# A third token block projected in the opening, and gate/up weights cast in one group only

**Profiler page.** The page is one execution under the profiler, slowest core; times in us unless marked ns, Lnnn a source line. Parts: engine busy times, 40 slices in busy tenths (PEclk is TensorE's granted clock), DMA queues, the critical chain, the costliest instruction groups (busy, mean ns, idle before and its releaser), DMA issues.

```text
span 1490.3 us, 26884 instructions; the slowest of 8 cores (1467.2 to 1490.3 us)
## 1 busy us (share of the span) xinstructions
PE 1388.1 (93%) x7252; PEld 618.4 (41%) x7394; DVE 941.7 (63%) x1584; ACT 776.8 (52%) x2437; POOL 796.2 (53%) x1320
## 2 busy tenths in 40 slices
PE   4885879799989999999999999999999999999998
PEld 2442333234434434444444444444444444444443
DVE  4764757568756566777766656666666566666321
ACT  4322646456645555555556655666656555665300
POOL 3663657667655555666646654444466544444411
PEclk9997989899999999999999999999999999999999
DMA  9989999999998989999998954344789553332633
GB/s 245 191 132 184 164 138 134 144 148 166 171 256 216 262 192 163 179 187 180 201 307 228 237 124 114 92 107 100 188 231 214 161 119 91 97 100 65 194 113 132
DMA packets 311383, 248.34 MB, mean 167 GB/s; under 512 B 214465, under 2 KB 271810, under 8 KB 311234
## 3 DMA queue, kind: packets, MB, share of 16 engines
q1 hardware_dynamic: 261664, 196.79, 56.2%
q0 software_dynamic: 48080, 47.98, 24.6%
q10 hardware_dynamic: 1490, 1.84, 0.4%
HBM read 213.19 MB, written 45.68 MB: 174 GB/s over the span
## 4 chain that ended last, share of the span: by engine, by line
PE 76%; DMA 9%; SPq 4%; DVE 3%; issue 3%; ACT 2%; POOL 2%; DVEq 0%; POOLq 0%; ACTq 0%
PE ps L790 37%; PE ps L807 21%; PE ps L821 7%; PE ps L712 5%; PE ps L754 4%; DMA wgu<-wgu_i 3%; PE ps L773 2%; DMA scr_q<-eo 2%; DMA w_pair<-wqk 2%; SPq L479 1%; DMA dT<-d_sb 1%; SPq L529 1%; POOL eo L622 1%; DVE negm L912 1%; DMA xrow<-x_attn 1%
## 5 line engine op out<-in xcount | busy, mean ns | idle before, releaser
L790 PE MATMUL ps<-xn_fm,wgu 128*128 128x512 bf16 x2998 | 679.1, 381 | 22.4 <-DMA wgu<-wgu_i 8.1
L1050 ACT ACTIVATE p_sb<-ps,negm 128x256 bf16<-128x256 f32 x1024 | 473.5, 474 | 400.6 <-DVE negm L912 397.8
L631 POOL TENSOR_SCALAR p_sb<-p_sb,rz 128x256 bf16<-128x256 bf16 x512 | 252.7, 494 | 479.8 <-DVE rz L917 479.2
L790 PEld LDWEIGHTS ps<-xn_fm,wgu 128*128 128x128 bf16 x3072 | 292.3, 98 | 385.9 <-issue 52.4
L912 DVE TENSOR_REDUCE negm<-ps 128x4 f32<-128x1024 f32 x256 | 312.0, 1219 | 137.5 <-PE ps L754 137.0
L807 PE MATMUL ps<-h_sb,wd_sb 128*128 128x512 bf16 x1500 | 342.0, 380 | 3.6 <-issue 2.5
L633 POOL TENSOR_SCALAR p_sb<-p_sb,rz,lamt 128x256 bf16<-128x256 bf16 x512 | 286.3, 559 | 0.0
L1038 ACT ACTIVATE th<-ps,zbias 128x512 f32<-128x512 f32 x256 | 175.9, 687 | 206.8 <-PE ps L807 105.6
L807 PEld LDWEIGHTS ps<-h_sb,wd_sb 128*128 128x128 bf16 x1536 | 147.8, 98 | 185.8 <-issue 12.9
L930 DVE SCALAR_TENSOR_TENSOR hu<-th,ps 128x512 bf16<-128x512 f32 x192 | 131.4, 684 | 136.0 <-ACT th L1038 133.6
L1050 ACT ACTIVATION_READ_ACCUMULATOR p_sb<-ps,negm 128x1 f32 x1024 | 209.2, 204 | 0.0
(11 more groups left out here) (63 smaller groups left out, 682.7 us busy)
## 6 DMA issues: line engine op xcount, KB each, us to landing
wd_sb<-scr_wd SPq DMA_DIRECT2D x46, 768.0 KB, 5.7
wgu<-wgu_i POOLq DMA_DIRECT2D x48, 512.0 KB, 9.9
wgu<-scr_gu SPq DMA_DIRECT2D x48, 512.0 KB, 3.7
xrow<-x_ffn SPq DMA_DIRECT2D x32, 512.0 KB, 6.3
xt<-x_res SPq DMA_DIRECT2D x64, 256.0 KB, 4.4
out<-xt SPq DMA_DIRECT2D x64, 256.0 KB, 3.5
scr_gu<-wgu SPq DMA_DIRECT2D x24, 512.0 KB, 7.3
scr_q<-eo SPq DMA_DIRECT2D x36, 256.0 KB, 6.2
```

Source lines behind the costliest of these rows:

```text
L631: e.tensor_scalar(p_sb[r][:, h, 0, :], p_sb[r][:, h, 0, :], rz[:, r, 2 * h:2 * h + 1], CY, ALU.mult, ALU.mult)
L790: ins = e.matmul(ring_bank(RB[b][0]), wgu[x][:, 8 * up + k, :], xn_fm[:, k, 512 * half:512 * half + 512], start=(k == 0), stop=(k == 7))
L1050: ins = e.activation(p_sb[u % 4][:, h, p, :], score_ps(u)[:, h, p, :], AF.Exp, bias=negm[:, u % 4, i:i + 1], scale=1.0, accum_out=zs[:, u ...
```

**Timings so far.**

| | before |
|---|---|
| time, median of 3 (lowest to highest) | 1499.73 us (1494.01 to 1504.09) |
| time of the profiled execution | 1491.83 us |
| its span, slowest core (all cores) | 1490.3 us (1467.2 to 1490.3) |
| TensorE busy | 1388.1 us, 93% |
| VectorE, ScalarE, GpSimd busy | 63%, 52%, 53% |
| mean granted TensorE clock of the cores | 0.981 to 0.990 |
| HBM read, written | 213.19 MB, 45.68 MB |

**Task.**

```python
xn = _layernorm(x)
q1 = (x @ Wq1)...; q2, k1, k2, v likewise; q1, k1 = _rope(q1, k1, sin, cos); ...
a = a1 - lam * a2                       # two softmax attentions in windows of 256, step 128
s = a.reshape(...)[:, :Lx] @ Wout + bout
gate = einsum('bsd,hd->bsh', xn, w_gate / 127)
up   = einsum('bsd,hd->bsh', xn, w_up / 127)
ffn  = einsum('bsh,dh->bsd', silu(gate) * up, w_down / 127)
x = x + s * silu(ffn)
```

**Change tried.** Token block 2 is now projected in the opening with the resident pairs: block 1 follows block 0 by two steps (three before) and block 2 by seven, in 16 steps (12 before). Its normalised rows (four row tiles) are transposed by TensorE in the opening, and its rows and its angle table lie where the output weights `wo_sb` come later. Only block 3 is still projected inside a group, in group two. The gate/up tiles are cast from int32 in group one alone, stored as bf16 there, and loaded from scratch in groups two, three and four. The beats of attention units, row tiles and weight loads are set anew, and the first weight pair is loaded in one piece instead of four.

```diff
--- before.py
+++ after.py
@@ -32,22 +32,23 @@
 def _beats():
 
     out, gs, ds = [], [], []
-    for n in range(12):
-        if 0 <= n - 3:
-            out += [("P", 1, JORD[n - 3], 0), ("P", 1, JORD[n - 3], 1)]
+    for n in range(16):
         if n < 9:
             out += [("P", 0, JORD[n], 0), ("P", 0, JORD[n], 1), ("S", 0, JORD[n], 0)]
-    out += [("V", 0, 0, 0), ("W", 0, 0, 0), ("V", 1, 0, 0)]
+        for blk, lag in ((1, 2), (2, 7)):
+            if 0 <= n - lag < 9:
+                out += [("P", blk, JORD[n - lag], 0), ("P", blk, JORD[n - lag], 1)]
+    out += [("V", 0, 0, 0), ("W", 0, 0, 0), ("V", 1, 0, 0), ("V", 2, 0, 0)]
     for g in range(4):
         gs.append(len(out))
         for m in range(24):
             for h in range(2):
                 out += [("G", g, m, h), ("U", g, m, h)]
-            if g < 2 and m % 2 == 0 and 4 <= m <= 20:
+            if g == 1 and m % 2 == 0 and 4 <= m <= 20:
                 j = JORD[(m - 4) // 2]
-                out += [("P", g + 2, j, 0), ("P", g + 2, j, 1)]
-            if g < 2 and m == 5:
-                out.append(("V", g + 2, 0, 0))
+                out += [("P", 3, j, 0), ("P", 3, j, 1)]
+            if g == 1 and m == 5:
+                out.append(("V", 3, 0, 0))
         ds.append(len(out))
         for h in range(2):
             for i in range(8):
@@ -62,15 +63,15 @@
 NU = 256
 NQD = NU // 4
 RL, RA, RT = 3, 6, 7
-LV = lambda q: 17 if q < 16 else 13
+LV = lambda q: 17 if q < 12 else 13
 
 
 def ub(u):
     if u < 64:
-        return GS[0] - 4 + 2 * u
+        return 58 + (31 * u) // 16
     if u < 128:
-        return GS[0] + 130 + (11 * (u - 64)) // 4
-    return GS[0] + 306 + (5 * (u - 128)) // 2
+        return 183 + (27 * (u - 64)) // 10
+    return 356 + (5 * (u - 128)) // 2
 
 
 U_AT, S_AT = {}, {}
@@ -142,11 +143,11 @@
 
 def _rows():
 
-    seq, at = [("A", i) for i in range(9)] + [("F", i) for i in range(8)], [None] * 17
+    seq, at = [("A", i) for i in range(13)] + [("F", i) for i in range(8)], [None] * 21
     for g in range(3):
-        if g < 2:
+        if g == 1:
             for i in range(4):
-                seq.append(("A", 9 + 4 * g + i))
+                seq.append(("A", 13 + i))
                 at.append(GS[g] - 8 + 4 * i)
         for i in range(8):
             seq.append(("F", 8 * (g + 1) + i))
@@ -156,9 +157,9 @@
 
 ROWS, ROW_AT = _rows()
 SEQ_OF = {r: s for s, r in enumerate(ROWS)}
-NI = 17
-STAT_INIT = {5: 0, 6: 1, 7: 3, 8: 5, 9: 9, 10: 12, 11: 15, 12: 18, 13: 21, 14: 24, 15: 27, 16: 30}
-LOAD_INIT = {9: 0, 10: 3, 11: 5, 12: 7, 13: 9, 14: 11, 15: 15, 16: 18}
+NI = 21
+STAT_INIT = dict(zip(range(5, NI), (0, 1, 3, 5, 11, 15, 19, 23, 27, 30, 33, 36, 39, 42, 45, 48)))
+LOAD_INIT = {s: STAT_INIT[s] - 7 for s in range(9, NI)}
 LOAD_AT, STAT_AT, NORM_AT, TR_AT = {}, {}, {}, {}
 for _s in range(5, NR):
     if _s < NI:
@@ -196,7 +197,7 @@
     for b, bt in enumerate(BEATS):
         if bt[0] in ("G", "U"):
             key = ("gu", bt[1], bt[2])
-        elif bt[0] == "P" and bt[1] >= 2:
+        elif bt[0] == "P" and bt[1] >= 3:
             key = ("p", bt[1], bt[2])
         else:
             continue
@@ -207,12 +208,12 @@
     rows = []
     for t, key in enumerate(tiles):
         x = t % 4
-        cast = key[0] == "p" or key[1] < 2
+        cast = key[0] == "p" or key[1] < 1
         if cast:
             casts[x] += 1
         else:
             loads[x] += 1
-        keep = key[0] == "gu" and key[1] == 1
+        keep = key[0] == "gu" and key[1] == 0
         if keep:
             stores[x] += 1
         rows.append((key, x, cast, (casts if cast else loads)[x], keep, stores[x], found[key][0], found[key][1]))
@@ -346,12 +347,16 @@
         gg = [sb(f"gg{i}", [128, 512], F32) for i in range(2)]
         prod = sb("prod", [128, 512], F32)
         xt = [sb(f"xt{i}", [128, 512], F32) for i in range(3)]
-        xna = sb("xna", [128, 8, 512], BF16, over=o_z)
+        xna1 = sb("xna1", [128, 8, 512], BF16, over=o_z)
         tab_sb = sb("tab_sb", [128, 3, 512], F32, over=o_z + 8192)
         r_e = [sb(f"r_e{i}", [128, 2, 512], BF16, over=o_z + 14336 + 2048 * i) for i in range(2)]
         r_o = [sb(f"r_o{i}", [128, 2, 512], BF16, over=o_z + 18432 + 2048 * i) for i in range(2)]
         eo = [sb(f"eo{i}", [128, 2, 512], BF16, over=o_z + 22528 + 2048 * i) for i in range(3)]
+        o_wo = at[0]
         wo_sb = sb("wo_sb", [128, 8, 8, 128], BF16)
+        xna2 = sb("xna2", [128, 8, 512], BF16, over=o_wo)
+        tab_2 = sb("tab_2", [128, 3, 512], F32, over=o_wo + 8192)
+        xna = [xna0, xna1, xna2, xna1]
         wv_sb = sb("wv_sb", [128, 8, 128], BF16)
         k_sb = sb("k_sb", [128, 2, AW], BF16)
         v_tm = sb("v_tm", [128, 17, 128], BF16)
@@ -403,6 +408,7 @@
         s_k = mksem("s_k")
         s_ts = mksem("s_ts")
         s_t1 = mksem("s_t1")
+        s_t2 = mksem("s_t2")
         s_rq = mksem("s_rq")
         s_eo = [mksem(f"s_eo{i}") for i in range(3)]
         s_cv = [mksem(f"s_cv{i}") for i in range(8)]
@@ -444,12 +450,9 @@
                     src = x_attn if kind == "A" else x_ffn
                     e.dma_start(out=xrow[XS[s]][:], in_=src[128 * i:128 * i + 128, :]).then_inc(s_x[XS[s]], 16)
 
-                def load_table(b):
-                    if b == 2:
-                        e.wait_ge(s_dr, FFN_OF(POS["P", 0, JLAST, 1]) + 1)
-                    else:
-                        e.wait_ge(s_ff, FFN_OF(O_B[15]) + 1)
-                    e.dma_start(out=tab_sb[:], in_=tab[:, :, TB(b):TB(b) + 512]).then_inc(s_tab, 16)
+                def load_table():
+                    e.wait_ge(s_ff, FFN_OF(O_B[15]) + 1)
+                    e.dma_start(out=tab_sb[:], in_=tab[:, :, TB(3):TB(3) + 512]).then_inc(s_tab, 16)
 
                 def store_heads(i):
                     j, tb, tn = _rot_span(i)
@@ -482,7 +485,7 @@
 
                 def fetch_weights(t):
                     key, x, _, _, _, _, _, _ = WT[t]
-                    kept = WT[WT_OF["gu", 1, key[2]]]
+                    kept = WT[WT_OF["gu", 0, key[2]]]
                     e.wait_ge(s_ws[kept[1]], 16 * kept[5])
                     e.wait_ge(s_ff, FFN_OF(WT[t - 4][7]) + 1)
                     if WT[t - 4][4]:
@@ -514,9 +517,9 @@
                             e.wait_ge(s_ff, FFN_OF(POS["U", g - 1, 23, 1]) + 1)
                         dst = xn_fm[:, :, 128 * c:128 * c + 128]
                     else:
-                        g, c = (i - 9) // 4, (i - 9) % 4
-                        e.wait_ge(s_ff, FFN_OF(O_B[15] if g == 1 else POS["V", 1, 0, 0]) + 1)
-                        dst = xna[:, :, 128 * c:128 * c + 128]
+                        c = i - 13
+                        e.wait_ge(s_ff, FFN_OF(O_B[15]) + 1)
+                        dst = xna1[:, :, 128 * c:128 * c + 128]
                     e.dma_start_transpose(out=dst, in_=xr[s % 2][:]).then_inc(s_xt[s % 2], 16)
 
                 def transpose_pair(v):
@@ -545,7 +548,7 @@
                     e.dma_start(out=out[pz, m], in_=xt[o % 3][:]).then_inc(s_so[o % 3], 16)
 
                 for s in range(9):
-                    if s == 5:
+                    if s == 4:
                         e.wait_ge(s_no, 1)
                     load_rows(s)
                 wd_next = 0
@@ -567,8 +570,8 @@
                         load_q(ch)
                     if b in TR_AT and TR_AT[b] >= NI:
                         transpose_rows(TR_AT[b])
-                    if b - 1 in GS[0:2]:
-                        load_table(GS.index(b - 1) + 2)
+                    if b - 1 == GS[1]:
+                        load_table()
                     while wd_next < len(WD_LOADS) and b >= _wd_beat(wd_next):
                         load_wd(wd_next)
                         wd_next += 1
@@ -583,9 +586,10 @@
             @blk.gpsimd
             def _(e):
                 def load_pair(j):
-                    e.dma_start(out=w_pair[j][:].rearrange("p (x a) b c -> p x (a b c)", x=4),
-                                in_=wqk[j].rearrange("p (x k) -> p x k", x=4),
-                                max_dma_last_dim=2048).then_inc(s_wp[j], 16)
+                    x = 1 if j == JORD[0] else 4
+                    e.dma_start(out=w_pair[j][:].rearrange("p (x a) b c -> p x (a b c)", x=x),
+                                in_=wqk[j].rearrange("p (x k) -> p x k", x=x),
+                                max_dma_last_dim=8192 // x).then_inc(s_wp[j], 16)
 
                 def cast_weights(t):
                     key, x, _, _, _, _, _, _ = WT[t]
@@ -647,13 +651,15 @@
                     if s in (1, 3):
                         load_pair(JORD[(s + 1) // 2])
                 for b in range(NB + 20):
-                    if b % 5 == 3 and b < 30:
-                        load_pair(JORD[3 + b // 5])
-                    if b == 30:
+                    if b in (1, 6, 11, 16, 22, 28):
+                        load_pair(JORD[3 + (1, 6, 11, 16, 22, 28).index(b)])
+                    if b == 36:
```

(33 more changed lines are left out.)

**Predicted.** The prediction took the opening and group one to be bound neither by TensorE alone nor by one transfer. Its terms, -15 - 7 - 6 + 4 = -24 us, gave about 1475 us; it predicted 1474 us, range 1447 to 1502.

**Effect.** The edit cost 0.57% of the run time.

The changed kernel takes 1507.28 us (median of 18 runs, 1495.89 to 1514.14) against 1498.07 us for the kernel before (18 runs beside it); the ratio is 1.0057, 95% interval 1.0036 to 1.0078. It is slower by half a per cent, where 1474 us was forecast. Disturbed runs, in which a die ran at a lower clock, are left out of all ratios here, though not of the medians.

The account below looks back on a forecast made before the run.

Parts of the forecast that it names:

- Moving the third block's 35 us out of group one: Opening and group one: 18 projections of the third block, 35 us, only move from group one into the opening.
- the query wait (15): Opening: the moved projections should cover the 15.3 us wait for the first query load; -15 us.
- the late rows (7): The 7.1 us wait for a late block's transposed rows goes as TensorE takes over the transposes; -7 us.
- the clock half restored (6): Opening and group one: fuller TensorE stretches bring back half of a 13 us clock loss; -6 us.
- 4 for more transposes: TensorE transposes four more row tiles, eight small products each; at most 8 us, taken as +4 us.
- Taking 24 casts out of group two and loading tiles instead pays little: Group two: removing 24 casts and adding 24 reloads should pay little, as TensorE does not wait there.
- The stores in group one cost nothing in the likeliest case: Group one: its 24 stores of 7.3 us beside the casts had no term in the -24 us sum.
- the strongest way to the other side: Group one: casts wait for slots' stores; 6.7 us at each of 8 down-weight conversions, +54 us, 1528 us; slower 0.12.

Follow-up runs that it names:

- the weights part alone: Kernel before, with gate/up tiles cast and stored in group one and loaded in groups two to four, opening and late projections unchanged: 1521.07 us, ratio 1.0189.
- the opening part alone: Changed kernel, with gate/up tiles again cast in groups one and two and stored in group two: ratio to before 0.9862, 1475.19 us in the profiled execution.

**Why the prediction was wrong.**

The main cause of the outcome: storing the gate/up tiles in group one costs about 41 us of that group's gate/up part and 29 us of the kernel's time, and that takes back more than the 21 us that the third block in the opening had won. That leaves 8 us lost, and 8.5 were measured (0.57% of 1498 us). (The part runs from ScalarE's first tanh of the group to the first one of its down steps; its times are medians of the eight cores in one execution of each kernel.) With gate/up casts and stores put back where they were and the opening kept, group one's gate/up part took 205.0 us, against 245.6 in the changed kernel and 259.7 before, and the kernel was faster than before (ratio 0.9862, interval 0.9797 to 0.9927). With the weights part alone that part of group one took 302.4 us and the kernel was slower (1.0189, interval 1.0128 to 1.0249).

- *Moving the third block's 35 us out of group one, with the query wait (15) and the late rows (7) gone, and the clock half restored (6), against 4 for more transposes: -24 us.* As a number for the opening part this held: alone it gave 1.4% of 1498 us, some 21 us. The split inside it was off, so that the nearness is partly luck. The query wait did go, but TensorE's waits up to the first gate fell only from 47 to 39 us, since the wait for normalised row tiles grew from 20.3 to 27.1 and new waits on the rotation came; the opening grew by 35.5 us where 24 were reckoned (35 and 4, less the 15). With the opening part alone group one's gate/up part gave 54.7 us where 48 were reckoned (35, 7 and 6), its down part took 5.4 us more and group two's gate/up part 4.0 less, and the rest 4.3 more, all three put at nothing: on the median core that is 13.6 us won. How much of it is owed to the new beats of attention and row tiles was not run apart.
- *The clock, half of whose loss was to come back.* In the full change it came back from 120 to 200 (1.00, where it had been 0.79 and 0.87) and was lost again in group one: 0.83 from 200 to 240 and 0.94 from there to 420, after holes in TensorE's work, where it had been 0.92 to 1.00. Reckoned as in the forecast, the loss from 120 to 420 was 15 us before, 14 after, and 8 with the opening part alone.
- *Taking 24 casts out of group two and loading tiles instead pays little.* Right: group two's gate/up part took 223.6 us with gate/up casts and stores in it and 223.6 with neither, both with the new opening. The gain of the weights part there was nil, though the kernel read 22 MB less from HBM.
- *The stores in group one cost nothing in the likeliest case.* This is the step that failed. They entered the sum at 0 and were named only as the strongest way to the other side, with 0.12 for a slower kernel. That each cast waits for the store of its slot was said, but it was priced in the wrong place: as TensorE waiting 6.7 us for a cast, once for each of 8 conversions. TensorE's wait for casts rose by only 4.6 us (8.1 to 12.7). The loss came through attention. GpSimd waited 85.1 us in ten casts for a store to leave the slot (5.6 us before, in group two), with the softmax scalings behind it in its program; VectorE waited 37.6 us for these, and TensorE 15.4 us for VectorE's gates (1.3 before).
- *What the price is made of.* With the same stores read from another buffer, so that no cast waited, the part took 230.1 us, 15.5 less, but the kernel hardly less time: ratio 1.0047 (1.0017 to 1.0076) against 1.0057 (1.0036 to 1.0078). With the casts put behind the scalings in GpSimd's program it was 226.3 us and 1.0029 (0.9996 to 1.0062). So the standstill of 85 us, the most striking row of the profile, is not shown to cost the kernel anything by itself: with it gone VectorE waited for attention's transposes instead, 49.9 us against 9.5. With 21 of those 24 stores also cut to 64 bytes a row the part took 214.2 us and the ratio was 0.9886 (0.9764 to 1.0008): most of the 29 us, some 24, go with the bytes. Small stores with the wait left in were not run, so the split holds for this order of steps alone. The bytes show in the transposes, whose issue took 1.8 us with no stores, 2.1 with small ones and 4.5 with whole ones (medians of the eight cores). With ScalarE issuing the whole stores in place of SyncE the part took 244.3 us, so SyncE's order of work does not explain them by itself, though that run also pays for ScalarE's issues. The last 9 us, 214.2 against 205.0, were not taken apart: three whole stores, 21 small ones and group two's first loads, which wait for stores in SyncE's program, are between the two kernels.
- *The hint that was there.* Before the change group one had a DMA share of 1.33 from 240 to 300 us and TensorE's only waits for casts; group two had 0.91 to 1.04 and no such wait. The same 24 casts and 24 stores fit into group two, where a cast waited 5.6 us in all, and not into group one, where 8 conversions of down weights and attention at one unit per 1.94 beats (2.5 or more later) run beside them; which of these fills it was not tested.

**What to carry to other kernels.**

Judge a transfer that moves by the stage it moves into: here total bytes fell and the time rose, because the stores went from a stage that had room to the one with the highest DMA share. A wait in front of a DMA in an engine's program holds up all that stands behind it there, so look for what else that engine does; but a long wait is not yet a price. Taking GpSimd's 85 us away moved the wait to the transposes and left the time within noise, and the stage times of one execution each, 15.5 us apart, had said otherwise: ask the ratio too. And where a change has two parts, price and run them apart: one gave 21 us here and the other, alone, cost 28.

**What the runs showed of the hardware.**

A transpose's issue on SyncE, 1.2 us at its shortest, took up to 18.0 us in group one while other transfers were under way, and longest with the stores on ScalarE's queue (median 6.4 us on that run's slowest core, 4.5 with the stores on SyncE's own queue): with a second queue in use the first one's transposes were slower. The same number of stores, 21 of 24 of them cut to 64 bytes a row, brought the median from 4.5 to 3.7 us (over the eight cores to 2.1) and the part from 230.1 to 214.2 us. Yet these small stores, of 8 KB each, landed 9.9 us after their issue (median), where whole ones of 512 KB had taken 10.4.
